# New written orders for all five queues of a two-layer decoder, with the identity matmuls in other places

## The chip, the cores and the metric

The kernel runs on one core of one Trainium2 chip. The metric is device time in microseconds (us), the median of three runs; lower is better. PE is TensorE, DVE is VectorE, ACT is ScalarE, POOL is GpSimd and SP is SyncE, whose queue issues the DMAs.

## The reference

x is 8 batches of 256 rows with 128 columns, the context 8 batches of 64 rows. Two layers of three blocks follow, each on a layer norm of x and added to x:

```python
x = x + L0_attn(norm(x))          # diagonal state-space mixer:      steps of layer "m"
x = x + L0_xattn(norm(x), ctx)    # cross attention, 16 heads of 8:   "x0"
x = x + L0_ffn(norm(x))           # attention, 16 heads of 4, then
                                  # 8 experts, the best 2 by softmax: "s0"
x = x + L1_attn(norm(x))          # attention with 4 key heads:       "s1"
x = x + L1_xattn(norm(x), ctx)    # rotary cross attention:           "x1"
x = x + L1_ffn(norm(x))           # 128 -> 512 -> gelu -> 128:        "f"
```

## The kernel before

Each batch is a list of some 150 steps made by `stream(b)`; a step is named here kind.layer.batch.part, so A.s0.3.7 is the eighth score step of layer s0 in batch 3. The context has short lists of its own (kind C, for a pair of batches). Up to four batches are in flight in the slots j = b % 4: batches 0 to 3 go first, then 4 to 7. The mixer is done for all eight batches at the start.

The kinds that the text speaks of, with the lines of the kernel:

- **T1**: moments of x on DVE (L1113 to L1117), 1/sqrt on POOL (L782 to L791), the normalised x on DVE (L1121), transposed on PE (L1495). T2, T3: projections (PE L1523, L1529). T4: one matmul group for all batches (L1542). T5: readout on PE (L1549) and gating on DVE (L1162 to L1167). T6: output projection on PE (L1555), added on DVE (L1173) to a base that POOL makes in four operations (L847 twice, L850, L852).
- **Z**: POOL clears the slot buffers that the early mixer of batches 4 to 7 borrowed (L832 to L841).
- **C.x0, C.x1**: context keys and values: part 0 on PE (L1563, L1566), DVE (L1194 to L1212) and POOL, which splits the keys in bf16 parts (L753 to L758); part 1 transposes them on PE (L1573) into kblk (DVE L1220).
- **P1, P2, P3**: moments and 1/sqrt as in T1; projection (PE L1583 or L1587, DVE L1235 and more); the split of q in three bf16 parts: ACT casts the first (L986), POOL makes the others (L826, L827, L829).
- **Q, K**: transposes of the split q and k (PE L1627, L1606), copied by DVE or ACT. **A**: scores for the row maxima (PE L1643 or L1648, DVE L1307 or L1310). **M**: transposed maxima, moved by a DMA on SP's queue into the q tile. **S**: scores again, exp on ACT (L1005). **V**: the values (L1685, L1694). **F1, F2, F3**: division, transposes, output projection; F3 has a base on POOL (L865).
- **R1, R2, R3**: router, gates and gate bias. **G, H**: the first matmul with gelu (PE L1747, ACT L1012) and the second (PE L1760) of experts or MLP. H.f ends a batch: its store is on SP's queue.

Nothing is scheduled at run time. The strings of `ORDER` say for each engine which list has the next step: a digit for a batch, a letter for the side steps of a batch (M, S, V, H and P4), w to z for a context pair. `schedule()` takes the next step of that list that uses the engine. The engines wait for one another by semaphores that count, and each works its own order strictly: a step that waits holds all that stand behind it. Some semaphores (stats_ready, rstd_ready, far_split_done) count in the order of the engine that raises them, so a consumer waits for all steps ahead of its own there.

A "+" in the string of PE puts one identity matmul, 128x512 in bf16 (L1485), ahead of the next step; `keep_busy` issues it into the bank that the step is about to fill, once that bank is free. Nobody reads its result.

All q splits are of POOL, by one line that the change leaves alone:

```python
    if s.kind == "P3":
        out = ("ACT", "POOL") if far_split(s) else ("DVE", "ACT")
```

Of the kernel before, what the change touches and what calls it, by code (L numbers as in the profile page):

```python
# [138 lines left out]
def engines(s):  # L139
# [18 lines left out]
    if s.kind == "R1":  # L158
# [6 lines left out]

ORDER = {
    "PE": (
        "02101324032541654763756w70+06+7402++312+++5ww670+++051x40++0+00a0++30+1aaaa++++1a+++aa101+++1010+0b0bab110+0b0"
        "20+b0000+200000a0w0b0b00aa0xaa2baaa1222aa++212c1aa1c++1cacaaa+1aa1+11aac11ab11a11101bcc0110bb10bbc011bb0b13ab0"
        "b103bb200aa2a202023003b33baad2b2baad3db2b2bc2b0b32dbd01++22d1d212200cd0013cc+00cc31c00cc310002cc21232121b11221"  # L170
        "231ccbbaab1003ccbbccbaabaa300cc00aa3c3a0c0cda33ac33aa23331aa3d2a1a32daa3a3d3d1d31aad11a11dd02dd020d112b3220112"
        "3022cccdb2212ccddccd1d0b11bddd11bb11ddbbbd0b0b013bbca32bb3b2b00ca3abbabb223a223x2b232322b32d1331cd1a2xadda1330"
        "d10302dccdccd2cc02c32120032dcc11122cc033cc3c3cb33c33c+c3c33c1d13bbc3ddbbdd332ddd33d2d3b3bdbd221d2d1dd1ddddd21d"
        "21312323c223+3cc1ccy3cc33c32+++d2++2d33ddd++++222d+y+++++dyd3++3+4342553433443e5455e544e+fee55ffzeeeff4++4f4f+"
        "4f4++55e54++++++4++4444+445444+++e544e4ee4e454ee4e54eef55ee5555ee5e5e+5fee5e5ee55ffe5f5f45f4ff54f7f44ff6ye6fff"
        "74fzfff47ff67447fh66744776hhe5eee4465hhg4eeeh54hge4h5576++5g445475447gg445454457fegfgffee7ee4gf57457f577h67e77"
        "ee67767+7fh4646ee4++4g4h4h4hh7f7ee6677hhh77h5e6e6e6e65h66ee6e66e7e7ghhe55gh+55h4h5hf5g5ghg55h4g5hg466ggf6h64g5"
        "h664ffhff667ggf7ff57g55g4g5g75ffgggfgg4447755ge5777f77hh7fh6eh4e6fhffh774feefhhf67fe67ehfef7+57667756756775647"
        "56476674g7hggg657g464574g55hghgh7hf675hhh776h7gh47fhh5f66ff66h+h6h66h6ff666fhgh6h5hh65g6g5hgg67ggg665gg76657gg"
        "75z7gg5gggggzgg7g77676h76+++667h+hh+h+++6+hh6+6hg76+gg7667gg++++++g+++g7g76++66776666"  # L180
    ),
    "DVE": (
        "23021560514473062741536707w06024123ww50657x40000a11003a11011100b0231100000000b200000000wx0202221c1112211111111"
        "c11011110011110a32aaa2223333aad2aa32222032d01222200001300100300222122b32232bbb00b4b3bb001300330033332331333333"
        "1111110220113021130ccccccc11111151000013ca22003322a2222222x312dd11dxd0d1200dd0d222321321122103333b33333311333b"
        "3233332212111223223c32231cy373332d22332dyy363343524443e545554f4ez55f444455544444444445444444554455555555555555"
        "45544y67z47e677h66777eee56e6hgeee445576444544444g744f7fff7f477f77767777676f446444447f7567767766665666677555555"
        "54555466664664667555475574445557ehhh6h4hh4ehh7676757777655774577744gggg47g557g55gg775f6776774566f6666666665665"
        "56576666777zz577767h66767h666g76667g77666676"
    ),  # L190
    "ACT": (
        "0210132435465767000aa11aa0000abb0202abbaaaa1aaa1aa1cca1aaa1aaaab01bc0c0bbbb00b0bb32b0b0032200002bbbb2ddbbbb0c1"
        "01dd120c3cccc113cc10cc111313c1aa11ccccaaaa3cacaccaad2a31ada2aa2d1aaddd1aa0dddd0222b20222d2b0122ddddbbddbbddbb3"
        "bbb32bb3bb2aacb3bb233b313313caa2103303cccc1c0c300ccd3c3ccccccc3dcbb2ddddddddbb2d12dd1dd2dddd131313cc3cc22dd222"
        "dd334453335eeffee44ff4545e454e5eeee5eeeeefeeeef5eeeeff4ff4ff4ff744f6ff6ff74ffff44445hh4544h54hge754554g755575e"
        "ggeeee745765h56e7he6ee6hhhhge6hhhee5eeh5ee6eegh45ghhhhgggf4hhgggfh4gh5ff7ffg47ff7ggggf7fgggg77677f777feeff6f77"
        "ff67fe6ef7h576654566645h76664644hhhh6hhghh6fhf6hhhhff65ghhhh5gg7gggg5gg75g75gggg7gggg666hh6hh7g7ggg76767666"
    ),
    "POOL": (
        "20153446775302610ww0641711050002x2211133220033331102002201x10140332211221333322y5334y55744644555z6747477666554"  # L200
        "447647755454566577z75766677666"
    ),
    "SP": (
        "waabbacacbbddccaadbdbaacxcbdbdc0c1dd2e3yfefeeffhhggeheghfgefehfhf4gg5hhgg76"
    ),
}

# [1633 lines left out]
```

## Time and profile before

| | |
|---|---|
| median of 3 runs (lowest, highest) | 713.21 us (711.94, 716.18) |
| the profiled execution: time, span | 713.38 us, 711.6 us |
| busy: PE, DVE, ACT, POOL | 606.1, 480.0, 440.5, 253.5 us |
| mean granted TensorE clock | 0.969 of full |

The profile is of one execution. Busy time is a union of instructions; a busy PE is not PE at its peak, since the ends of matmuls are modelled. A clock of 1 is 2.4 GHz, 0.5 is 1.2 GHz; a number between is a mean over the stretch.

### The profile page before, as it was taken

The numbers are of one execution on the slowest core, as the hardware profiler recorded it, in microseconds if no ns is written. First come the engines' busy times: TensorE is split into PE (matmuls) and PEld (weight loads), VectorE is DVE, ScalarE is ACT, GpSimd is POOL, SyncE is SP. The second block draws the span as 40 slices with busy tenths as digits, with TensorE's granted clock in tenths as the row PEclk, the third lists the DMA queues.
The fourth block names the chain that finished last, engine by engine and source line by source line (L and its number), as shares of the span: only waits on it lengthen the run. The fifth ranks groups of instructions, "written<-read, shape, count | busy, mean of one in ns | idle before, by whom it ended". The sixth has DMA issues, their size and how long they took to land.

```text
span 711.6 us, 13368 instructions
## 1 busy us (share of the span) xinstructions
PE 606.1 (85%) x5031; PEld 415.5 (58%) x5076; DVE 480.0 (67%) x1364; ACT 440.5 (62%) x876; POOL 253.5 (36%) x455
## 2 busy tenths in 40 slices
PE   4775778999999998989877778898999998999776
PEld 1554434586675765865545533586765576865544
DVE  6364586857877767777755567666698866877552
ACT  4610245877887678776634437767778878567433
POOL 5896954243132213250443253303332403321331
PEclk9897999999999999999999999999999999999999
DMA  6700000000000000000000000000000000000000
GB/s 209 271 0 8 1 1 2 1 2 2 1 2 2 1 2 1 9 2 3 9 8 9 17 1 2 2 1 1 2 1 3 2 1 1 2 11 1 9 2 15
DMA packets 11528, 11.05 MB, mean 16 GB/s; under 512 B 4008, under 2 KB 10568, under 8 KB 11208
## 3 DMA queue, kind: packets, MB, share of 16 engines
q1 hardware_dynamic: 11464, 10.20, 4.5%
q8 instruction: 40, 0.66, 0.4%
q14 instruction: 24, 0.20, 0.1%
HBM read 8.86 MB, written 1.07 MB: 14 GB/s over the span
## 4 chain that ended last, share of the span: by engine, by line
PE 53%; DVE 20%; POOL 15%; ACT 7%; issue 3%; DMA 1%; another core or an unknown queue 0%; ACTq 0%; DVEq 0%; POOLq 0%
PE psB L1747 9%; PE psA L1760 8%; PE psO L1694 6%; DVE negmax L1310 5%; PE psB L1668 5%; PE psA L1648 5%; PE psM L1627 3%; POOL qs L827 3%; ACT P L1005 2%; DVE negmax L1307 2%; POOL qs L829 2%; POOL spare L826 2%; DVE QT L1298 2%; POOL rstd L791 1%; PE psM L1720 1%
## 5 line engine op out<-in xcount | busy, mean ns | idle before, releaser
L1005 ACT ACTIVATE P<-psB 128x512 f32<-128x512 f32 x320 | 178.1, 598 | 70.9 <-PE psB L1662 34.6
L1310 DVE TENSOR_REDUCE negmax<-psA 128x2 bf16<-128x512 f32 x256 | 166.0, 689 | 37.1 <-PE psA L1648 22.7
L1668 PE MATMUL psB<-QT,kz_s 128*128 128x256 bf16 x512 | 90.9, 275 | 6.9 <-ACT P L1005 3.1
L1012 ACT ACTIVATE P<-psB,W 128x256 f32<-128x256 f32 x160 | 66.1, 471 | 32.1 <-PE psB L1747 28.6
L1648 PE MATMUL psA<-kz_s,QT 128*128 128x512 bf16 x211 | 75.7, 386 | 10.0 <-DVE negmax L1310 4.9
L1694 PE MATMUL psO<-P,vp 128*32 128x256 f32 x1024 | 69.0, 389 | 1.7 <-ACT P L1005 1.6
L1747 PE MATMUL psB<-xnT,w 128*128 128x256 f32 x256 | 66.1, 390 | 0.1
L1760 PE MATMUL psA<-w,P 128*128 128x128 f32 x512 | 65.8, 277 | 0.2
L1668 PEld LDWEIGHTS psB<-QT,kz_s 128*128 128x128 bf16 x512 | 40.8, 98 | 42.7 <-ACT P L1005 16.9
L784 POOL TENSOR_SCALAR veps<-mv 128x2 f32<-128x2 f32 x40 | 9.0, 226 | 155.0 <-DVE mv L1117 154.4
L1387 DVE SCALAR_TENSOR_TENSOR x<-psA,qf,x 128x128 f32<-128x128 f32 x128 | 38.8, 345 | 37.1 <-PE psA L1760 36.6
L1760 PEld LDWEIGHTS psA<-w,P 128*128 128x128 f32 x512 | 61.7, 192 | 2.1 <-issue 0.6
L1627 PE MATMUL psM<-identb,qs 128*128 128x128 bf16 x448 | 36.2, 222 | 20.9 <-POOL qs L829 20.7
L1307 DVE TENSOR_REDUCE negmax<-psA 128x8 bf16<-128x512 f32 x64 | 41.8, 682 | 15.3 <-PE psA L1643 15.1
L1747 PEld LDWEIGHTS psB<-xnT,w 128*128 128x128 f32 x256 | 46.5, 194 | 6.7 <-ACT P L1005 0.9
L1648 PEld LDWEIGHTS psA<-kz_s,QT 128*128 128x128 bf16 x256 | 24.4, 99 | 37.8 <-DVE negmax L1310 18.5
L946 ACT COPY xnT<-psM 128x256 f32<-128x256 f32 x40 | 14.9, 373 | 50.8 <-PE psM L1495 50.4
L1627 PEld LDWEIGHTS psM<-identb,qs 128*128 128x128 bf16 x448 | 28.5, 99 | 30.2 <-POOL qs L829 26.4
L1298 DVE COPY QT<-psM 128x1024 bf16<-128x1024 bf16 (+1 forms) x48 | 30.7, 641 | 21.7 <-PE psM L1627 21.6
L1694 PEld LDWEIGHTS psO<-P,vp 128*32 128x32 f32 x1024 | 27.4, 110 | 26.9 <-issue 10.2
L782 POOL TENSOR_SCALAR veps<-mv 128x2 f32<-128x2 f32 x16 | 3.1, 191 | 98.4 <-DVE mv L1117 97.8
L826 POOL TENSOR_TENSOR spare<-qf,qs 128x256 f32<-128x256 f32 (+1 forms) x32 | 19.8, 620 | 50.0 <-ACT qs L986 49.8
(252 smaller groups left out, 1205.4 us busy)
## 6 DMA issues: line engine op xcount, KB each, us to landing
P<-decay_rows SPq DMA_DIRECT2D x4, 512.0 KB, 5.9
w<-expert_w SPq DMA_DIRECT2D x2, 1024.0 KB, 10.0
x<-x SPq DMA_DIRECT2D x8, 128.0 KB, 5.4
QT<-spare SPq DMA_DIRECT2D x64, 4.0 KB
y<-base SPq DMA_DIRECT2D x8, 128.0 KB, 1.8
W<-weights SPq DMA_DIRECT2D x1, 940.0 KB, 6.5
rows<-bias_rows SPq DMA_DIRECT2D x1, 680.0 KB, 7.1
wc<-state_out SPq DMA_DIRECT2D x1, 512.0 KB, 9.0
```

What stands on the lines that cost most here:

```text
L1005: act.activation(P[:, p, :, :].rearrange("p a s -> p (a s)"), psB[:, s.u % B_BANKS, :], ACT.Exp, scale=LAYERS[s.L]["scale"]).then_inc(b_dr ...
L1012: ins = act.activation(P[:, p, f, :], psB[:, s.u % B_BANKS, f * S:f * S + S], ACT.Gelu, bias=bias[:, n:n + 1])
L1298: dve.tensor_copy(dst, src).then_inc(misc_drained[m], 1)
L1307: dve.tensor_reduce(maxima(s), ps.rearrange("p (m a c) -> p a m c", a=2, c=C), AX.X, ALU.max, negate=True).then_inc(a_drained[s.a % A_BANK ...
L1310: dve.tensor_reduce(maxima(s), ps.rearrange("p (h c) -> p h c", h=2), AX.X, ALU.max, negate=True).then_inc(a_drained[s.a % A_BANKS], 1)
L1387: ins = dve.scalar_tensor_tensor(x[s.b][:, t, :], ps[:, t * D:t * D + D], gate[j][:, t, s.q:s.q + 1], x[s.b][:, t, :], ALU.mult, ALU.add)
L1627: ins = pe.transpose(bf(m)[:, i * S + t * 128:i * S + t * 128 + 128], qs[L["W"]][previous(s, "P3", s.L).qset][:, h:h + HB, :], identb[:, :])
L1648: ins = pe.matmul(ps, QT[j][:, h // L["HB"], t * 128:t * 128 + 128], keys_of(s)[:, kv:kv + 2, :].rearrange("p h s -> p (h s)"), start=True ...
L1668: ins = pe.matmul(ps[:, i * S:i * S + S], keys_of(s)[:, kv + i, kc * 128:kc * 128 + 128], QT[j][:, h // L["HB"], :], start=True, stop=True)
L1694: ins = pe.matmul(psO[32 * c:32 * c + 32, s.o, u, :], vp[j][:, lo:lo + 32], P[:, sources[2 * kc + c // 2].p, c % 2, :], start=(half == 0 a ...
L1747: ins = pe.matmul(psB[:, s.u % B_BANKS, f * S:f * S + S], w[:, n * 128:n * 128 + 128], src[:, :], start=True, stop=True)
L1760: ins = pe.matmul(psA[:, s.a % A_BANKS, t * D:t * D + D], P[:, g.p, n % 2, t * 128:t * 128 + 128], w[:, k * D:k * D + D], start=(n == 0), ...
```

## The change

Only the strings of `ORDER` are other ones. The instructions, their shapes, the tiles and the semaphores are the same, but for the number of identity matmuls: 108 before, 67 after. Of its steps, PE has 606 of 1297 in other places, DVE 405 of 704, ACT 187 of 657, POOL 96 of 140 and SP 29 of 75. ACT changes as often between its exp steps (S, R1) and gelu steps (G), 45 times, at the same pairs of lists.

```diff
     "PE": (
-        "02101324032541654763756w70+06+7402++312+++5ww670+++051x40++0+00a0++30+1aaaa++++1a+++aa101+++1010+0b0bab110+0b0"
+        "1023105++4231450647362765w70+0++6405ww12351200+4x67++10+++000a7+003aaaa1aaa++10++11010+0b0+++++++b+++b11a+00b0"
...
     "DVE": (
-        "23021560514473062741536707w06024123ww50657x40000a11003a11011100b0231100000000b200000000wx0202221c1112211111111"
+        "320153760412541670423567w06005421ww132015x4706000a27003a11011100b011000b0000020000000w00x202221c11212111111c11"
...
     "POOL": (
-        "20153446775302610ww0641711050002x2211133220033331102002201x10140332211221333322y5334y55744644555z6747477666554"
-        "447647755454566577z75766677666"
+        "3012475160645w2370w014561702000x2211133122005333112300022x11640001331221221333322y334y5454454557z6744777666655"
+        "4474477555446655577z7766667676"
...
     "SP": (
-        "waabbacacbbddccaadbdbaacxcbdbdc0c1dd2e3yfefeeffhhggeheghfgefehfhf4gg5hhgg76"
+        "waabbacacbbddccaaddbbaacxcbdbdcc0ddyef1efee2ffhh3ggeheghfgefehfhfgghhgg7456"
```

The strings decoded, where the text follows them (before, then after; steps that stand alike on both sides are left out of the shorter rows):

```
POOL, opening
 - T1.m.2 T1.m.0 T1.m.1 T1.m.5 T1.m.3 T1.m.4 T6.m.4 T1.m.6 T1.m.7 T6.m.7 T6.m.5 T6.m.3 T6.m.0 T6.m.2 T6.m.6 T6.m.1
   P1.x0.0 C.x0.0 C.x1.0 P3.x0.0 Z.6 Z.4 P1.x0.1 Z.7 P3.x0.1 F3.x0.1 F3.x0.0 Z.5 P1.s0.0
 + T1.m.3 T1.m.0 T1.m.1 T1.m.2 T1.m.4 T1.m.7 T1.m.5 T6.m.1 T1.m.6 T6.m.0 T6.m.6 T6.m.4 T6.m.5 C.x0.0 T6.m.2 T6.m.3
   T6.m.7 P1.x0.0 C.x1.0 P3.x0.0 P1.x0.1 Z.4 Z.5 Z.6 P3.x0.1 Z.7 F3.x0.0 P1.x0.2 P1.s0.0
DVE, first eight moments (.0) and normalisations (.1) of T1
 - 2.0 3.0 0.0 | 2.1 1.0 5.0 6.0 0.1 5.1 1.1 4.0 4.1 7.0
 + 3.0 2.0 0.0 1.0 | 5.0 3.1 7.0 6.0 0.1 4.0 1.1 2.1 5.1 4.1
PE, after T4
 - T5.0 T5.6 T5.7 T5.4 T6.0 T5.2 T5.3 T5.1 T6.2 T5.5 C.x0.0.1 C.x1.0.0 T6.6 T6.7 P1.x0.0.1 P2.x0.0 T6.5 T6.1 C.x0.2.0 T6.4 Q.x0.0.0
 + T5.0 T5.6 T5.4 T6.0 T5.5 C.x0.0.1 C.x1.0.0 T5.1 T5.2 T5.3 T6.5 T6.1 T6.2 P1.x0.0.1 P2.x0.0 T6.4 C.x0.2.0 T6.6 T5.7 P1.x0.1.1 Q.x0.0.0
DVE, same stretch
 + C.x0.0.0 T5.0 T5.6 T6.0 P1.x0.0 T5.5 T5.4 T5.2 T5.1 C.x0.0.1 C.x1.0.0 T6.1 T5.3 T6.2 P2.x0.0
PE, later pieces
 - Q.x1.2.0 P1.f.1.1 V.s1.3.3                 + P1.f.1.1 V.s1.3.3 Q.x1.2.0
 - Q.x1.3.0 S.x1.2.2 S.x1.2.3                 + S.x1.2.2 S.x1.2.3 Q.x1.3.0
 - Q.x0.4.0 G.f.3.0                           + G.f.3.0 Q.x0.4.0
 - Q.x0.7.0 S.s0.5.14 S.s0.5.15 Q.x0.6.0      + S.s0.5.14 Q.x0.6.0 S.s0.5.15 Q.x0.7.0
 - P4.s1.4 P2.s1.4 V.x0.7.1 R1.s0.5           + R1.s0.5 P2.s1.4 V.x0.7.1 P4.s1.4
ACT
 - G.f.3.1 P3.x0.5                            + P3.x0.5 G.f.3.1
identity matmuls on PE, by their place in PE's order (before, after)
   up to A.s0.1.0: 36, 30   from there to H.f of batch 0: 3, 5   from there to Q.s0.5.1: 39, 12
   from there to A.x1.7.1: 8, 10   to the end: 22, 10
```

The bar in DVE's row is where it stops for the decay rows (`store_rows`, L1076), before its first step that is not a moment of batches 0 to 3.

## Rows read from the trace of the kernel before

**Rows 1.** The page: busy time of each engine; the chain by engine.
```profile
PE 606.1 (85%) x5031; PEld 415.5 (58%) x5076; DVE 480.0 (67%) x1364; ACT 440.5 (62%) x876; POOL 253.5 (36%) x455
PE 53%; DVE 20%; POOL 15%; ACT 7%; issue 3%; DMA 1%; another core or an unknown queue 0%; ACTq 0%; DVEq 0%; POOLq 0%
```

**Rows 2.** Windows: stretch, its length, busy us (instructions) of each engine, granted clock, DMA.
```profile
40.00:60.00 20.00, 9.62 (x71) 6.20 (x62) 10.53 (x32) 0.37 (x1) 18.95 (x25) 0.84 0.00 0
...
95.90:111.00 15.10, 11.79 (x78) 5.56 (x82) 14.12 (x29) 7.27 (x12) 9.03 (x14) 0.93 0.01 2
...
400.00:420.00 20.00, 16.01 (x116) 9.07 (x118) 10.24 (x35) 9.37 (x19) 8.65 (x17) 0.91 0.01 1
```

**Rows 3.** Timeline of POOL, opening: start, us, line, operation [idle before, its end].
```profile
16.61 0.19 POOL L782 TENSOR_SCALAR veps<-mv 128x2 f32<-128x2 f32 x1 [4.27 <-DVE mv L1117]
...
24.87 1.65 POOL L847 TENSOR_SCALAR kz_s<-x,mv,rstd 128x128 f32<-128x128 f32 x2
...
28.22 0.19 POOL L782 TENSOR_SCALAR veps<-mv 128x2 f32<-128x2 f32 x1
...
32.41 1.65 POOL L847 TENSOR_SCALAR kz_s<-x,mv,rstd 128x128 f32<-128x128 f32 x2
...
49.15 2.40 POOL L847 TENSOR_SCALAR kz_s<-x,mv,rstd 128x128 f32<-128x128 f32 x2
...
56.67 0.23 POOL L784 TENSOR_SCALAR veps<-mv 128x2 f32<-128x2 f32 x1
...
57.67 0.83 POOL L753 TENSOR_TENSOR kw<-ckf,zero 128x384 bf16<-128x384 f32 x1
...
68.46 0.67 POOL L826 TENSOR_TENSOR spare<-qf,qs 128x256 f32<-128x256 f32 x1 [1.42 <-ACT qs L986]
...
70.31 0.67 POOL L829 TENSOR_TENSOR qs<-spare,qs 128x256 bf16<-128x256 f32 x1
```

**Rows 4.** Timeline of PE, opening.
```profile
51.87 0.59 PE L1549 MATMUL psB<-QT,wc 128*128 128x256 f32 x2
60.18 1.03 PE L1573 MATMUL psM<-identb,kw 128*128 128x128 bf16 x8 [7.72 <-POOL kw L758]
```

**Rows 5.** Timeline of DVE, opening.
```profile
14.41 0.69 DVE L1076 COPY QT<-psB 128x512 f32<-128x512 f32 x1 [1.63 <-PE psB L1419]
...
45.78 0.29 DVE L1200 TENSOR_TENSOR ckf<-psM,rows 128x128 f32<-128x128 f32 x1
...
61.25 1.78 DVE L1220 COPY kblk<-psM 64x512 bf16<-64x512 bf16 x4 [7.60 <-PE psM L1573]
```

**Rows 6.** Waits: who waited for whom, us in total, times, longest us.
```profile
PE psM L1627 <- POOL qs L829: 20.7, 17, 2.1
```

**Rows 7.** Timeline of PE: two runs of identity matmuls.
```profile
416.19 2.77 PE L1485 MATMUL psM<-identb 128*128 128x512 bf16 x6
...
690.49 1.47 PE L1485 MATMUL psB<-identb 128*128 128x512 bf16 x6
```

**Rows 8.** Timeline of PE, between the two halves of the batches.
```profile
345.42 0.62 PE L1627 MATMUL psM<-identb,qs 128*128 128x128 bf16 x8 [1.86 <-POOL qs L829]
...
359.60 0.62 PE L1627 MATMUL psM<-identb,qs 128*128 128x128 bf16 x8 [1.81 <-POOL qs L829]
...
387.64 0.62 PE L1627 MATMUL psM<-identb,qs 128*128 128x128 bf16 x8 [1.33 <-POOL qs L829]
388.09 3.62 PE L1747 MATMUL psB<-xnT,fw 128*128 128x256 f32 x8
```

**Rows 9.** Timelines of ACT and POOL, same place.
```profile
392.47 0.83 ACT L986 CAST qs<-qf 128x768 bf16<-128x768 f32 x1
...
393.38 0.67 POOL L826 TENSOR_TENSOR spare<-qf,qs 128x256 f32<-128x256 f32 x1 [4.19 <-ACT qs L986]
```

**Rows 10.** Timeline of PE, second half of the batches.
```profile
463.65 0.62 PE L1627 MATMUL psM<-identb,qs 128*128 128x128 bf16 x8 [2.05 <-POOL qs L829]
...
492.21 0.44 PE L1495 MATMUL psM<-W,qf 128*128 128x128 f32 x2 [2.68 <-DVE qf L1369]
```

More of the change, by code:

```diff
@@ L167 @@
     "PE": (
-        "02101324032541654763756w70+06+7402++312+++5ww670+++051x40++0+00a0++30+1aaaa++++1a+++aa101+++1010+0b0bab110+0b0"
-        "20+b0000+200000a0w0b0b00aa0xaa2baaa1222aa++212c1aa1c++1cacaaa+1aa1+11aac11ab11a11101bcc0110bb10bbc011bb0b13ab0"
-        "b103bb200aa2a202023003b33baad2b2baad3db2b2bc2b0b32dbd01++22d1d212200cd0013cc+00cc31c00cc310002cc21232121b11221"
-        "231ccbbaab1003ccbbccbaabaa300cc00aa3c3a0c0cda33ac33aa23331aa3d2a1a32daa3a3d3d1d31aad11a11dd02dd020d112b3220112"
@@ L172 @@
[L172 to L180, printed above, removed]
+        "1023105++4231450647362765w70+0++6405ww12351200+4x67++10+++000a7+003aaaa1aaa++10++11010+0b0+++++++b+++b11a+00b0"
@@ new lines @@
+        "0b020002000bbw00+a000baa0a0x0a2aaa222a12ca11aa11ccaaca+2a1a1aa11ac1b1a11a111c0cb11010bb10b1b10cbb1ba03b1b0032b"
+        "b002a2002aa23003b33baad2bbaadd23bb22bcb2b03dbd0122dd1212220d0c01+3cc00cc3++010c31c00cc00c1221b132211221a2231bb"
+        "ccab1003ccbbccbaabaa300cc00aa3c3a0c0cda33ac33aa23331aa3d2a1a23daa3a13dd3d3a1ad11a11+20dddd11020d2b32321120cc02"
+        "2db22cc12ccddcd1d1b1bdd1d0b1b1d1dbbbd00bb013bbca032bb32bb30caabb+bab22322ba32x23232232b33c1dd1daxa1d2a1330d103"
+        "02dccdccd2ccc20322001231cdc1122cc033cc++3c3cb33c33cc3c3c31d1bbc33ddbbdd332ddd33dd233bbdd2b21d2d1dd1dd+ddd1d213"
@@ new lines @@
+        "221323c3223+cc1ccycc+3c3332d223++d3ddd222+yddyd334342553343443e54++555e4fe4eezff5+5eeeff4+4ff44f455e5444444454"
+        "444e544ee44ee4544ee5e4ee55ee555f5eeee555efee55ee55ffe5ff+455f4ff54f7f44ff6y6f7ff4ef4zffff6f744777fh4666477h5he"
+        "eee46ghh544eeeh54hg54he675+++5g4455474gg4745445454feffgg7fee74fee4g5577f577h67e77+6e7e7677f46he46e44ghh444hh7f"
+        "7ee6767hhh+7h7e6e56e6e566eh6e6e6e67e7ghhe55gh55h4h5hf5g5ghgh554g5g6h4g66gfh46g5h646fhff667fggf7ff557gg54g7g55f"
+        "fgggfgg444757ge55777fh7h776fhh4ee6hffhf477feehhf67fe76ffehf++7567e6775675766457764577664g7hggg66g4577445hg55hg"
@@ L181 @@
+        "gh7h765h77hh67fhh4gf7fhh566ff66hh6h6h6f6f666fhgh6h5hh6g5gh5gg+667ggg76gg5676576gg75+zgg5gggggzgg7g776++76h66+7"
+        "6+h+h7hh+++6hh66hg++76gg7667gggg7g7666776666"
     ),
     "DVE": (
-        "23021560514473062741536707w06024123ww50657x40000a11003a11011100b0231100000000b200000000wx0202221c1112211111111"
-        "c11011110011110a32aaa2223333aad2aa32222032d01222200001300100300222122b32232bbb00b4b3bb001300330033332331333333"
-        "1111110220113021130ccccccc11111151000013ca22003322a2222222x312dd11dxd0d1200dd0d222321321122103333b33333311333b"
@@ L186 @@
[L186 to L189, printed above, removed]
+        "320153760412541670423567w06005421ww132015x4706000a27003a11011100b011000b0000020000000w00x202221c11212111111c11"
@@ new lines @@
+        "1101113011101105a3222aaa23333aad2aa2322032d012222200013001000300212b22222323bbb00bb3bb300100330033733233313331"
+        "33111112020113311200cccccc6c1111111000013ca223030222a22222223x1dd4x1d1d0d1200dd0d2222312311221033333b333331133"
+        "33b233332212111232223c3232cy133332d22332dyy33343524443e545554f4ez55f444455544444444445444444554455555555555554"
+        "55544y674z67e77h76677ee65eeg6heee45457445644447444g4fff77ff477f77767777676f446444447f5767677766656666677555554"
+        "5555564664666466755547557444555e7hh6hh4hh4ehh776675777775654777547g4ggg4g5775g55gg7756776f774566f6666666665655"
@@ L190 @@
+        "67566676767zz577767h66677h666g76667g77666676"
     ),
     "ACT": (
[L192 to L195, printed above, removed]
@@ L196 @@
-        "ggeeee745765h56e7he6ee6hhhhge6hhhee5eeh5ee6eegh45ghhhhgggf4hhgggfh4gh5ff7ffg47ff7ggggf7fgggg77677f777feeff6f77"
-        "ff67fe6ef7h576654566645h76664644hhhh6hhghh6fhf6hhhhff65ghhhh5gg7gggg5gg75g75gggg7gggg666hh6hh7g7ggg76767666"
+        "13021045234567670001aa1aa0000bba0202bbaa1aaaaaa1aa1cc1aaaa1aaaab01bc0c0bbbb00bb0bb320b3020002002bbbb2ddbbbbc01"
+        "0d11d20c3cc1cc31c1ccc0113111ac3a11ccccaaaa3cacaccdaa2a31ada2aa1d2aaddd1aa0dddd2022b2202220d2b12ddddbbddbbddbb3"
+        "bbb32bb3bb2aa3cbbb233b331c331aa2103303cccc1cc0030cc3dc3ccccccccd3bb2dddddddd2bbd12dd1dd2dddd131313cc3cc22dd222"
@@ L198 @@
+        "dd334453353eeffee44ff4545e454e5eeee5eeeeeeeeef5feeeeff4ff4ff4ff744f6f6f4ff7ffff45444hh4544h54hg574e554g75555eg"
+        "g7ee47ee576h556ee76heegh6hhhe6hhhee5ee5heeee6gh45ghhhhgggh4fghggfh4gh5f7fff4g7ff7ggggff7gggg777f67777fee6fff77"
+        "f67feff7h65e76654656465667h66444hhhh6hh6hhgffh6hhhhff65ghhhh5gg7gggg7gg557g5gggg7gggg666hh6hh7g7ggg76767666"
     ),
     "POOL": (
-        "20153446775302610ww0641711050002x2211133220033331102002201x10140332211221333322y5334y55744644555z6747477666554"
```

## The prediction

> **What bounds the kernel now.** I read the page first: PE is busy 85% of the span, and half of the chain that ended last is PE's [rows 1]. So the kernel as a whole is PE's, but a change of order can only remove time in which PE has nothing to do, and that is not spread evenly. The windows come next: from 40 to 60 us PE is busy 9.62 of 20 us and POOL 18.95; from 95.9 to 111 it is DVE, with 14.12 of 15.10; from 400 to 420, where the first four batches end and the last four begin, no engine is full [rows 2]. The timelines then show who is late. In the opening POOL works through the bases of eight batches (T6) before it splits the first context keys, and PE and DVE both stand still for it, 7.72 and 7.60 us [rows 3 to 5]. In the view of the waits the largest cause on PE's side is the split of q on POOL: 17 waits, 20.7 us, at the transposes of Q [rows 6].
>
> The sum is made against the profiled execution, 713.38 us, which lies 0.17 us above the median of the runs.
>
> **The opening, POOL's order.** The end to watch is that of P3.x0.0 on POOL, since Q.x0.0.0 and all attention hang on it: 70.31 + 0.67 = 70.98 us now [rows 3]. The new order of POOL worked out:
>
> - POOL's fifth T1 (batch 4) counts on the last of the eight moments, as the semaphore counts in DVE's order. DVE passes the decay rows at 14.41 + 0.69 = 15.10 [rows 5]. Then come the gain multiply, four moments and two normalisations. Before, the gain, one normalisation and one moment stood between 15.10 and POOL's start at 16.61 [rows 3]; so a moment or a normalisation is some 0.6 us, and POOL starts at about 19.2. Its first four T1 lie in the gap of 4.27 us that it has now [rows 3].
> - Four T1: two take 32.41 - 28.22 = 4.19 [rows 3], so 8.4, to 27.6.
> - Eight T6 took (28.22 - 24.87) + (56.67 - 32.41) = 27.6, 3.45 each [rows 3]. Five stand ahead of C.x0.0: to 44.9. They wait for nothing but 1/sqrt of the same engine.
> - C.x0.0 splits in 60.18 - 57.67 less a few hundredths, 2.46 [rows 3, 4]: to 47.3, where it was 60.13. Its keys come from DVE, at 46.1 before [rows 5]; the new order puts that step ahead of T5.0, so they are there in time.
> - Three T6, 10.4, and P1.x0.0, 1.0: to 58.7. C.x1.0, half as wide, takes at most the same 2.46: to 61.1. P3.x0.0 takes 70.98 - 68.46 = 2.52 [rows 3]: to 63.6.
>
> That is 7.4 us earlier. What must fit under it: PE, released at 47.3, does C.x0.0.1 (1.03 [rows 4]), C.x1.0.0 and two T5, some 3 us, before DVE gets T5.1. DVE then does T5.2, T5.1, the four copies (1.78 [rows 5]), C.x1.0, T6.1, T5.3, T6.2 and P2.x0.0: 21 instructions beside the copies, at 10.53 / 32 = 0.33 each [rows 2], 8.7 in all. So q is at ACT at about 59.0 and cast (0.83 [rows 9]) at 59.9, just under POOL's 61.1. If that cover is gone, each us of DVE there costs one. From P3.x0.0 to P3.x0.1 POOL has the same work on both sides (three Z and a P1), so the lead stays. The reductions of A.s0.0, from 96 to 111, are bound by DVE at 94% [rows 2]: they move as a block, and that C.x1.0.1 now stands ahead of four of them on PE I count at nothing, hidden by DVE. F3.x0.0's base on POOL now comes after the fourth Z: it is ready at about the time that F3 needs it, 0 to 0.5 us.
>
> Bounds: none of the lead, if DVE's part is 7.4 us longer than I think; and 9.5, if C.x1.0 takes half as long as C.x0.0 and DVE's moments come at 18. I take 7.4, since POOL's rows carry nearly all of it.
>
> POOL's pairs of L847 take 1.65 us where DVE stands still and 2.40 while DVE gates T5 [rows 3]. The Trainium skill, in "SBUF — State Buffer" (Who interferes with whom), says that a VectorE instruction with two SBUF inputs and a GpSimd instruction that reads SBUF block each other. By that rule the three T6 that now run under T5 and the context copies would each pay that 0.75 more, some 2.3 us, and the opening would give 5.1. By the rows, one such pair is in my mean of 3.45 already, so the sum goes by the mean.
>
> **Between the halves, PE's order.** Four waits lie one after another.
>
> - Q.x1.2.0 waits 1.86 for POOL [rows 8]; P1.f.1.1 and V.s1.3.3, two transposes and 16 matmuls whose inputs are ready, now go ahead of it. At most 1.9, at least 0: I take 1.0.
> - Q.x1.3.0 waits 1.81 [rows 8]; only two S, four matmuls, go ahead: between 0 and 1.8, nearer 0: 0.4.
> - Q.x0.4.0 waits 1.33, and behind it stood G.f.3, which ran at half clock, 3.62 us [rows 8]. Its gelus stood ahead of the cast of P3.x0.5 on ACT, and POOL idled 4.19 us for that cast [rows 9]. Now the first half of G.f.3 goes ahead of Q, and the cast ahead of the second gelu. From 0.8 (one gelu step) to 4.19: I take 2.5.
> - Identity matmuls: 39 to 12 in this stretch. One costs (1.47 - 0.38) / 5 = 0.22 at full clock, twice that at half [rows 7]. All on the path: 27 x 0.22 = 5.9; all inside waits: 0. The six that took 2.77 stood between K.s0.4 and Q.s0.4.0, and end after q is split [rows 7]; many others stand where PE waits anyway. I take 2.0.
>
> Together 5.9. Each of these places is followed within some 2 us by a wait for DVE, ACT or a DMA, which shows itself when PE comes earlier. I halve it: 3.0, with 0 and 8 as bounds.
>
> **The second half.** Q.x0.7.0 waits 2.05 [rows 10] while x0.6's q, split first, is ready; Q.x0.6.0 and an S go ahead: 0.7. R2.s0.5 waits 2.68 for the gates [rows 10]; R1.s0.5 goes three steps earlier on PE, but P2.s1.4 then stands inside its chain on DVE: 1.0. The last 50 us lose 12 identity matmuls, all where PE waits for q or the maxima, hidden: 0. The other exchanges of S, A, G and H inside the two plateaus I put at 0, between -4 and +4: PE has some work at hand there whichever order it takes. SP's stores of batches 1 to 5 move behind other transfers; F3.x0.5 on POOL reads a buffer freed by one of them, with several steps before its sum is wanted: 0. ACT changes its tables as often as before: 0.
>
> **Sum.** 7.4 + 3.0 + 1.7 = 12.1, so 713.38 - 12.1 = 701.3, and 701.1 beside the median. I predict 701 us.
>
> **The rivals.**
>
> - *The opening alone.* The later waits only change their names: 713.2 - 7.4 = 705.8, or 709 if DVE's steps take 3 of it. For it: each later gain hangs on one wait of 1 to 3 us. Against it: the orders move just those steps that waited.
> - *All of it.* The 5.9 between the halves counts whole, and the plateaus give 3 too: 713.2 - 7.4 - 5.9 - 1.7 - 3 = 695.
> - *No change.* The lead is lost again on DVE before 111 us: four moments and the copies stand elsewhere in its order, and if T5.2 and T5.1 hold C.x0.0.1's copies until POOL's old time, P3.x0.0 ends where it did: 713.
> - *Slower: the clock.* PE was granted 0.84 from 40 to 60 and 0.91 from 400 to 420, after stretches in which it stood idle [rows 2], and at half clock its six identity matmuls took 2.77 for 1.47 [rows 7]. With 41 fewer of them, PE is idle more between the halves and at the end. The Trainium skill, in "TensorE: Matmul & The Clock Gate" (HAM oscillation — how this bites in real kernels), says that idle gaps bring the clock down and that the work after each gap starts at half rate; the trace agrees in its low windows. Half clock on 4 us of matmuls, as at G.f.3 [rows 8], costs 2 us. It decides from six such places more (12 us); with eight, the time is 717. Against it: the path in the opening is POOL's, and between the halves the gaps get shorter too.
>
> **How the numbers follow.** My forecast 0.46 (696 to 704.5), all of it 0.12 (689 to 696), the opening alone 0.25 (703 to 709.5), no change 0.10 (within 709.6 to 716.8), the clock 0.07 (above that). 0.5%, 3.6 us, is about what a measurement of this kernel can tell from no change. Faster: 0.46 + 0.12 + 0.25 = 0.83; the same 0.10; slower 0.07. From 690 to 710 lie 0.46, nearly all of the opening alone, most of "all of it" and a little of no change: 0.8.
>
> **What the changed profile would show.** POOL's P3.x0.0 ends at 62 to 65 us; PE's wait for kw (L1573) is gone or under 2 us and its transposes are at 46 to 49; K.s0.0 (L1606, now at 94.80) comes 6 to 9 us earlier. The waits of PE for qs come to 14 to 17 us instead of 20.7. P3.x0.5 follows P3.x0.4 on POOL with under 2 us of idle time. The granted clock is low in about as many windows as before. The prediction is wrong if DVE, not POOL, ends last at P2.x0.0; if the lead at K.s0.0 is there but gone at 335 us; or if the clock is halved over most of the stretch between the halves.

## The result, and the profile after

The new kernel takes 688.73 us (median of 4 runs, 688.0 to 690.7), the old one beside it 713.05: a ratio of 0.9656 [0.962, 0.9693], 24.3 us less. The forecast was 701 us with a range of 690 to 710: the direction was right, the gain is twice the forecast 12.1, and the median lies 1.3 us below the range. The profiled execution took 690.70 us (span 688.9).

The page of the kernel after (busy time; the chain by engine), for [rows 1]:

```profile
PE 602.7 (87%) x4989; PEld 415.6 (60%) x5035; DVE 477.1 (69%) x1364; ACT 439.5 (64%) x876; POOL 253.0 (37%) x455
...
PE 57%; DVE 23%; ACT 7%; POOL 6%; issue 3%; DMA 1%; another core or an unknown queue 1%; SPq 0%; ACTq 0%; DVEq 0%; POOLq 0%
```

POOL's share of the chain fell from 15% to 6%. The waits of PE for split q, for [rows 6]:

```profile
PE psM L1627 <- POOL qs L829: 4.1, 6, 1.3
```

From 20.7 us in 17 waits to 4.1 in 6; the forecast was 14 to 17. Where the time came from is best seen by a lead: the start of a step's first weight load on PE before, less that after.

| step on PE | before | after | lead |
|---|---|---|---|
| C.x0.0.1 | 60.18 | 46.22 | 14.0 |
| Q.x0.0.0 | 71.03 | 62.95 | 8.1 |
| K.s0.1.0 | 124.08 | 115.13 | 8.9 |
| A.x1.2.0 | 347.19 | 332.83 | 14.4 |
| Q.x1.3.0 | 359.60 | 343.88 | 15.7 |
| A.s0.4.4 | 422.21 | 403.76 | 18.5 |
| H.s0.5.0 | 502.88 | 480.51 | 22.4 |
| A.x1.7.1 | 670.33 | 645.17 | 25.2 |
| H.f.6.0 | 706.66 | 683.98 | 22.7 |

The opening gave 8.9 up to K.s0.1, the first plateau (K.s0.1 to A.x1.2) 5.4, the stretch between the halves 4.1, the second half 6.7 more, and the last 39 us took 2.5 back. Each trace is of one execution, so a lead holds the difference of the two clocks as well; the windows below show how much. The opening on POOL and PE, for [rows 3, 4]:

```profile
45.67 0.49 POOL L758 TENSOR_TENSOR kw<-kres,kw 128x128 bf16<-128x128 f32 x1
46.15 1.84 POOL L847 TENSOR_SCALAR base<-x,mv,rstd 128x128 f32<-128x128 f32 x2
...
59.19 0.31 POOL L758 TENSOR_TENSOR kw<-kres,kw 128x64 bf16<-128x64 f32 x1
60.37 0.67 POOL L826 TENSOR_TENSOR spare<-qf,qs 128x256 f32<-128x256 f32 x1 [0.86 <-ACT qs L986]
...
62.21 0.69 POOL L829 TENSOR_TENSOR qs<-spare,qs 128x256 bf16<-128x256 f32 x1
```

```profile
46.22 0.62 PE L1573 MATMUL psM<-identb,kw 128*128 128x128 bf16 x8 [1.30 <-POOL kw L758]
```

P3.x0.0 ends at 62.21 + 0.69 = 62.90 (63.6 forecast, 70.98 before), and PE's 7.72 us in front of the context keys are 1.30. POOL is done with C.x1.0 at 59.19 + 0.31 = 59.50 and then stands 0.86 us for the cast of q, which hangs on DVE's P2.x0.0: DVE, not POOL, ends last there. Then the places of [rows 8, 10], timeline of PE:

```profile
331.12 0.62 PE L1627 MATMUL psM<-identb,qs 128*128 128x128 bf16 x8
...
343.89 0.62 PE L1627 MATMUL psM<-identb,qs 128*128 128x128 bf16 x8
...
373.58 0.61 PE L1627 MATMUL psM<-identb,qs 128*128 128x128 bf16 x8
...
445.42 0.62 PE L1627 MATMUL psM<-identb,qs 128*128 128x128 bf16 x8
...
471.74 0.44 PE L1495 MATMUL psM<-W,qf 128*128 128x128 f32 x2 [1.19 <-DVE qf L1369]
```

No bracket stands behind Q.x1.2, Q.x1.3, Q.x0.4 and Q.x0.7 (the first four rows): the waits of their matmuls, 1.86, 1.81, 1.33 and 2.05 us, are gone, and R2.s0.5 waits 1.19 for 2.68. On POOL P3.x0.5 waits 1.30 us for its cast, for [rows 9]:

```profile
375.51 0.67 POOL L826 TENSOR_TENSOR spare<-qf,qs 128x256 f32<-128x256 f32 x1 [1.30 <-ACT qs L986]
```

Last the windows, of before and then of after: the plateau, the stretch between the halves up to A.s0.4.4, and the end from A.x1.7.1. After the length stand the busy times, then the granted clock.

```profile
124.08:347.19 223.11, 207.25 (x1796) 144.62 (x1818) 164.12 (x456) 166.57 (x331) 61.67 (x108) 0.99 0.01 2
347.19:422.21 75.02, 59.86 (x457) 39.69 (x455) 44.08 (x135) 34.19 (x60) 28.67 (x50) 0.93 0.04 10
...
670.33:706.66 36.33, 26.58 (x201) 16.87 (x199) 18.20 (x53) 13.65 (x27) 7.99 (x13) 0.98 0.02 5
```

```profile
115.13:332.83 217.70, 207.06 (x1807) 145.14 (x1830) 164.08 (x472) 167.83 (x334) 63.48 (x112) 1.00 0.01 2
332.83:403.76 70.93, 54.54 (x423) 38.43 (x422) 41.95 (x125) 32.43 (x59) 26.05 (x44) 0.88 0.03 7
...
645.17:683.98 38.81, 27.96 (x190) 17.70 (x188) 17.81 (x53) 13.66 (x27) 7.98 (x13) 0.87 0.04 12
```

In the plateau PE is as busy as before (207.06 us for 207.25) and idle 10.6 us for 15.9: the gain there is idle time. (Some matmul records are missing from each trace; with 1829 of them instead of 1807 the trace of new_late_identities, which has the same orders and identity matmuls there, shows 209.62 us, so the idle times are upper bounds.) In the other two the clock got worse.

How much of such a difference is the clock alone shows in runs that have the same orders in a stretch. First two_waits_alone (an experiment below), with the orders and identity matmuls of before from 347 us on; then identities_alone, with the old orders and the new identity matmuls, the plateau and the stretch between the halves:

```profile
347.22:418.72 71.50, 56.26 (x457) 37.69 (x454) 43.88 (x135) 34.20 (x60) 28.69 (x50) 0.99 0.04 11
666.62:705.05 38.43, 28.79 (x202) 18.18 (x200) 18.37 (x53) 13.76 (x27) 8.00 (x13) 0.91 0.02 4
```

```profile
123.65:345.34 221.69, 206.31 (x1799) 143.89 (x1821) 163.95 (x456) 166.50 (x331) 61.82 (x108) 1.00 0.01 2
345.34:419.94 74.60, 55.16 (x432) 38.38 (x429) 44.07 (x135) 34.40 (x60) 28.77 (x50) 0.89 0.04 10
```

Between the halves the old orders take 75.02 us at a clock of 0.93 and 71.50 at 0.99; the last stretch takes 36.33 at 0.98 and 38.43 at 0.91. With equal identity matmuls and nearly equal clocks the new orders give 221.69 - 217.70 = 4.0 us in the plateau and 74.60 - 70.93 = 3.7 between the halves.

### The profile page after: what moved, and what is told of

Read it like the earlier page. It is cut to its first block, busy times and chain, and to the rows that moved or that the text cites. A ratio compares the mean times of both kernels' runs of the same rounds, so it can differ in the third digit from the quotient of the medians.

```text
span 688.9 us, 13280 instructions
## 1 busy us (share of the span) xinstructions
PE 602.7 (87%) x4989; PEld 415.6 (60%) x5035; DVE 477.1 (69%) x1364; ACT 439.5 (64%) x876; POOL 253.0 (37%) x455
## 4 chain that ended last, share of the span: by engine, by line
PE 57%; DVE 23%; ACT 7%; POOL 6%; issue 3%; DMA 1%; another core or an unknown queue 1%; SPq 0%; ACTq 0%; DVEq 0%; POOLq 0%
PE psA L1760 10%; PE psB L1747 9%; PE psO L1694 6%; DVE negmax L1310 6%; PE psA L1648 5%; PE psB L1668 5%; ACT P L1005 3%; PE psM L1627 2%; PE psO L1685 2%; DVE negmax L1307 2%; PE psM L1704 2%; DVE QT L1298 2%; PE psM L1720 2%; PE psA L1643 2%; PE psB L1662 1%
## 5 line engine op out<-in xcount | busy, mean ns | idle before, releaser
L1747 PE MATMUL psB<-xnT,w 128*128 128x256 f32 x256 | 64.1, 383 | 0.0
L1387 DVE SCALAR_TENSOR_TENSOR x<-psA,qf,x 128x128 f32<-128x128 f32 x128 | 38.8, 345 | 25.1 <-PE psA L1760 24.3
L1648 PEld LDWEIGHTS psA<-kz_s,QT 128*128 128x128 bf16 x256 | 23.8, 98 | 39.0 <-DVE negmax L1310 22.4
L986 ACT CAST qs<-qf 128x768 bf16<-128x768 f32 (+1 forms) x32 | 24.1, 754 | 19.2 <-DVE qf L1235 8.3
```

The costliest lines, as they stand in the source:

```text
L1387: ins = dve.scalar_tensor_tensor(x[s.b][:, t, :], ps[:, t * D:t * D + D], gate[j][:, t, s.q:s.q + 1], x[s.b][:, t, :], ALU.mult, ALU.add)
L1648: ins = pe.matmul(ps, QT[j][:, h // L["HB"], t * 128:t * 128 + 128], keys_of(s)[:, kv:kv + 2, :].rearrange("p h s -> p (h s)"), start=True ...
L1747: ins = pe.matmul(psB[:, s.u % B_BANKS, f * S:f * S + S], w[:, n * 128:n * 128 + 128], src[:, :], start=True, stop=True)
```

## Experiments

Theory 1: each stretch's gain is waits of PE that the orders took away, and it stays. Against it: later stretches live off the opening's lead (A), the 41 fewer identity matmuls do it (B), moved Q steps alone do little (C). Each ratio, with its 95% interval, and each "us less" is to runs of the old kernel on the same chip; the medians of these lie between 712.7 and 713.7 us.

**One stretch new, the rest old.** Four kernels, with the new orders of all engines, and the identity matmuls that go with them, in one part or two:

```diff
 PE's steps    0..135 | 136..664 | 665..1296
-              old    | old      | old
+opening_alone new    | old      | old
+plateau_alone old    | new      | old
+second_half   old    | old      | new
+opening_and_plateau new | new   | old
```

> The new orders of all engines up to the end of the opening (PE's first 136 steps, DVE's 66, ACT's 53, POOL's 40, SP's 18), with the identity matmuls of that stretch; the old ones behind it. Theory 1 (each stretch's waits, once removed, stay removed; the stretches add up): 8 us less, the lead of Q.x0.0.0, so about 705. Rival A (the plateaus got faster only because the opening gave them slack, or the other way round): the lead of 8 us is eaten up behind 111 us, 709 or more, or grows to over 12, under 701.

> The old opening; the new orders of the first plateau up to about Q.x1.3 (PE's steps 136 to 664, DVE's 66 to 373, ACT's 53 to 340, POOL's 40 to 95, SP's 18 to 48); the old ones behind it. Theory 1: the 5.4 to 7.7 us that the lead grew there, so 705.5 to 708, with PE's waits for split q in the plateau (4.8 us before K.s0.1 to A.x1.2) under 1.5. Rival A: within 2 us of before.

> The old orders up to about Q.x0.4, the new ones from there to the end. Theory 1: the lead there grew from 14.3 to 22.7, so 7 to 9 us less, about 705. Rival A: under 3 us, since less work is late there.

> The new orders from the start to about Q.x1.3 (PE's steps 0 to 664 and the other engines' to the same place), the old ones behind it. Independent parts: 4.7 and 5.8 us less, 702 to 703. Theory E (the old first plateau gives away 2 us of an early opening, the new one does not): the lead of the new kernel at Q.x0.4, 14 us, less what the stretch behind takes, 698 to 700.

Measured: opening 708.92, 0.9953 [0.9928, 0.9978], 4.7 us less; plateau 707.84, 0.992 [0.9895, 0.9946], 5.8 less; second half 705.97, 0.99 [0.985, 0.995], 7.7 less; opening and plateau 696.09, 0.9771 [0.9732, 0.981], 16.6 less. The second half gives 7.7 by itself and 24.3 - 16.6 = 7.7 behind the rest: it doesn't live off the lead, so rival A falls there. The plateau and the second half came as theory 1 had it; the opening alone gave less than its 8 us, just under rival A's 709, and opening and plateau together gave more than either theory said, 6 us more than one by one. The waits of PE behind the new opening with old orders, from K.s0.0 to K.s0.1, show two that the new kernel has not:

```profile
PE psM L1573 <- DVE kblk L1220: 1.1, 1, 1.1
...
PE psM L1583 <- DVE spare L1301: 1.0, 1, 1.0
```

**The seam.** There PE was still in the new order and DVE in the old. The same two with a cut at one place:

```diff
-cut: PE 136, DVE 66,  ACT 53, POOL 40, SP 18
+cut: PE 156, DVE 117, ACT 66, POOL 40, SP 18
```

> As the run with the new opening alone, but the new orders go on to one place on all engines (PE's first 156 steps, DVE's 117, ACT's 66, POOL's 40, SP's 18), where the earlier cut let DVE go back to the old order 20 us ahead of PE. Seam theory (the 2 us that the earlier run lost behind 87 us, and the 6 us that opening and plateau gave beyond their sum, came from that cut): the lead at K.s0.1 is 9 us and stays, 8 to 9.5 us less, 703.5 to 705. Rival (the old plateau itself gives an early opening away): about the earlier 4.7, 707.5 to 709.

> The old orders up to the new cut, the new ones of the plateau from there to about Q.x1.3, the old ones behind. Seam theory: with the run above it sums to the 16.6 us of opening and plateau together, so 6.5 to 8.5 us less, 704 to 706.5, and none of it ahead of V.s0.2. Rival: again 5.8, 707 to 708.

Measured: opening 705.49, 0.9888 [0.9851, 0.9924], 7.6 less; plateau 706.32, 0.9899 [0.9866, 0.9932], 6.8 less. They sum to 14.4 of the 16.6; the 2.2 left is within the intervals (each some 2.6 us to a side). The seam made most of the gap: half an opening costs 3 us of it. The plateau came as the seam theory had it, the opening 0.5 us above its range.

**The opening without POOL's order.**

```diff
 opening_alone
-POOL: T1 x7, T6.1, T1.6, T6 x4, C.x0.0, T6 x3, ...
+POOL: as in the old kernel (eight T6 ahead of C.x0.0); identity matmuls too
```

> As the run with the new opening alone (PE, DVE, ACT, SP new up to 111 us), but POOL's order is the old one throughout. Theory 1 (POOL's order is the opening's gain): P3.x0.0 ends on POOL within 1 us of its old 70.98, no gain, 712 to 715. Rival: PE's and DVE's new orders carry part of it: P3.x0.0 ends 2 us or more earlier.

721.71 us, 1.0111 [1.0071, 1.0152]: not equal but 8.5 us slower than before, worse than either theory said. Waits and timeline of DVE, and POOL's end of P3.x0.0:

```profile
DVE spare L1164 <- PE psB L1549: 13.0, 1, 13.0
```

```profile
75.47 0.74 POOL L829 TENSOR_TENSOR qs<-spare,qs 128x256 bf16<-128x256 f32 x1
```

The new DVE order puts T5.2 and T5.1 ahead of the context copies, PE's puts them behind the transposes of C.x0.0, and those wait for POOL. Without POOL's part DVE stands 13.0 us, and P3.x0.0 ends at 76.21. So the new orders of PE, DVE and ACT are good only with POOL's. Whether POOL's order gives the gain without theirs was not run.

**The steps Q.** Only Q on PE goes to its new places (old kernel), back to the old ones (new kernel), or to the new ones beside a new opening (both cuts), or, behind the new opening and plateau, from Q.x0.4 on:

```diff
-Q.x1.2.0 P1.f.1.1 V.s1.3.3    Q.x1.3.0 S.x1.2.2 S.x1.2.3    Q.x0.4.0 G.f.3.0   ...
+P1.f.1.1 V.s1.3.3 Q.x1.2.0    S.x1.2.2 S.x1.2.3 Q.x1.3.0    G.f.3.0 Q.x0.4.0   ...
```

> The old orders and identity matmuls; only the transposes and scores of Q behind the opening (Q.x1.0 to Q.x1.3, Q.x0.4 to Q.x0.7, Q.x1.5) stand on PE where the new order has them, eight of them behind one to eight other steps. Theory 1 (PE's waits for split q are what the exchanges removed): the waits of PE at these steps fall from 10.9 to under 4 us, and the time by 4 to 8: 705 to 709. Rival C (the other exchanges of S, A, G, H on PE and of the casts on ACT carry it; a Q moved back only lets the wait stand elsewhere): under 2 us less, 711 or more.

> The new orders and identity matmuls; only the same steps Q on PE go back to their old places among the others. Theory 1: the waits for split q come back, 4 to 8 us more than the new kernel's 688.7: 693 to 697. Rival C: within 2 us of it, under 691.

> The new opening of all engines (to 111 us), the old orders behind it, and on PE the steps Q behind the opening at their new places. Independent parts: 4.7 and 3.7 us less, as each gave alone, so 704.5 to 705.5. Theory E (a moved Q pays its full 8.1 us, as in the new orders, once the opening lies early): 4.7 and 8.1, 700 to 701. What is left from here to the new kernel's 688.7 is then the other exchanges' and their meeting's with the rest.

> The opening to the wider cut, and the steps Q behind it at their new places on PE, all else old. Seam theory with theory 1: 9 us and the 3.7 to 8.1 of the moved Q, 696 to 701; what remains to 688.7 is the other exchanges'. Rival: 704 or more.

> As the run with opening and plateau new and the rest old (696.1), with the steps Q.x0.4 to Q.x0.7 and Q.x1.5 of the rest at their new places on PE too. Theory 1 (the waits for split q are most of the second half's 7.4 us): 4 to 6 us less, 690 to 692. Rival C (the chain of the gates at R2.s0.5 and the cast ahead of Q.x1.7 are): 1 to 3 less, 693 to 695.

| kernel | us | ratio to the old kernel | what the moves of Q gave |
|---|---|---|---|
| q_moves_alone | 709.54 | 0.9954 [0.9927, 0.998] | 3.7 |
| q_moved_back | 696.84 | 0.9759 [0.9715, 0.9803] | 8.1 (696.84 - 688.73) |
| opening_and_q | 706.69 | 0.9914 [0.9883, 0.9944] | 1.3 (6.0 - 4.7) |
| opening_wide_and_q | 703.11 | 0.9848 [0.981, 0.9886] | 2.4 (10.0 - 7.6) |
| first_half_and_late_q | 695.49 | 0.9744 [0.9705, 0.9783] | 1.0 (17.6 - 16.6) |

The moves of Q are worth 8.1 us among the new orders, as theory 1 had it, and 1 to 4, for all or the late ones of them, among old ones. Of these 3.7 and 8.1 are clear of noise; 1.3, 2.4 and 1.0 are differences of two ratios with intervals of 2 to 3 us to either side. Theory E fails, and theory 1 in its simple form.

Some of the 8.1 may be the clock. Between Q.x1.3 and Q.x0.5 q_moved_back took 37.77 us at 0.77 for 34.48 at 0.85, with PE busy 28.58 us for 26.18; old Q places with more identity matmuls there were not run. In the plateau, where the clock was 0.99 or 1.00, the old orders took 221.69 us (identities_alone), with only Q moved 221.61 (q_moves_alone), the new ones with Q at its old places 220.59 (q_moved_back), and all together 217.70: neither part gives much without the other.

The last run of the table shows two of the waits. Weight loads of Q.x0.7, of the second part of Q.x0.6, and of R2.s0.5 there:

```profile
445.88 0.45 PEld L1627 LDWEIGHTS psM<-identb,qs 128*128 128x128 bf16 x8 [1.26 <-POOL qs L829]
...
453.49 0.45 PEld L1627 LDWEIGHTS psM<-identb,qs 128*128 128x128 bf16 x8 [1.24 <-DVE QT L1298]
...
475.98 0.20 PEld L1495 LDWEIGHTS psM<-W,qf 128*128 128x128 f32 x2 [3.21 <-DVE qf L1369]
```

The wait at Q.x0.7 fell from 2.24 to 1.26 on its weight loads, and 1.24 us stand new at Q.x0.6, for a copy that DVE has in the old order. In the new kernel the two are 0.41 and 0; R2.s0.5 still waits what it did before (3.17), and 1.68 there.

**Single exchanges of the plateau; the gates.** Two steps of PE alone in the old kernel, shown here; and F1 to F3 and R1 to R3 of all four engines, beside opening_and_q:

```diff
-S.s0.3.4 S.s0.3.5 F1.s1.0.0 R1.s0.2.0      M.x1.0.1 A.s1.2.0 A.s1.2.1
+R1.s0.2.0 S.s0.3.4 S.s0.3.5 F1.s1.0.0      A.s1.2.0 A.s1.2.1 M.x1.0.1
```

> The old kernel with two exchanges of the plateau alone, on PE: the gate transposes R1.s0.2.0 go ahead of three steps, and the maxima transpose M.x1.0.1 behind two. Theory 1 (single exchanges take single waits away: R2.s0.2.0 waited 1.34 and M.x1.0.1 1.55, and 0.41 and 0.21 in the new kernel): both waits fall to those values, and the lead is 0.9 at H.s0.2.6 and 2.2 at G.s0.3.6, 710 to 712 in the end. Rival (exchanges pay only in company, as the late Q did): one wait or both stay, or stand again within ten steps, lead under 0.7 at G.s0.3.6.

> As the run with the new opening and the moved Q; behind the opening the steps of the feed-forward bases and gates (F1, F2, F3, R1, R2, R3) stand at their new places among the others too, on PE, DVE, ACT and POOL. Theory 1 (the gates' chain and POOL's bases released PE late, 2.68 us at R2.s0.5 and less elsewhere): 1 to 3 us less than that run. Rival F (only S, A, G and H, the bulk of PE's plateau, give the rest): within 1 us of it.

The two alone: 713.48, 1.0013 [0.9994, 1.0033], no change. M.x1.0.1's wait fell from 1.55 to 0.42, R2.s0.2.0's only from 1.34 to 1.19. So the rival had it. DVE's timeline, first of this run, then of the new kernel:

```profile
231.90 0.62 DVE L1327 TENSOR_TENSOR on<-psM,rden 128x64 f32<-128x64 f32 x4
232.43 0.16 DVE L1333 TENSOR_TENSOR lg<-psM,rows 128x16 f32<-128x16 f32 x1
```

```profile
221.10 0.17 DVE L1333 TENSOR_TENSOR lg<-psM,rows 128x16 f32<-128x16 f32 x1
...
221.98 0.62 DVE L1327 TENSOR_TENSOR on<-psM,rden 128x64 f32<-128x64 f32 x4
```

PE had the gates' transposes ready earlier, but DVE's old order does F1.s1.0 (L1327) first; the new one begins the gates (L1333) and does F1 behind. The gates beside opening_and_q: 714.30, 1.0023 [0.9994, 1.0052], that is 7.6 us more than opening_and_q's 706.69 and outside both theories: moved on all four engines, but with the old orders around them, these steps lose. At A.x1.2.0 that run is 9.2 us behind (350.87 for 341.63). Which of the plateau's other exchanges carry how much stays open.

**Identity matmuls.**

```diff
 identities_alone:        old orders, counts before the steps as in the new kernel (108 -> 67)
 new_with_old_identities: new orders, counts as in the old kernel (67 -> 108)
 new_late_identities:     new orders, new counts up to Q.x1.2, old counts from there to the end (106)
```

> The old orders of all steps, with the identity matmuls of the new kernel (67 for 108, each ahead of the same step as there). Theory 1 (the gain is in the orders): within 3 us of before, 710 to 716, rather slower as the clock falls more often. Rival B (the plateaus and the stretch between the halves gain from the 41 identity matmuls fewer): 5.9 to 9 us less, 704 to 707.

> The new orders of all steps, with the old kernel's 108 identity matmuls, each ahead of the same step as there. Theory D (identity matmuls stand in waits and hold up the clock; 67 of them are too few): the granted clock rises from 0.96 to 0.965 or more and the time falls by 2 to 5 us, 684 to 687. Theory 1's sum (they are on the path between the halves, 0.22 us each): 2 to 6 us more, 690 to 695.

> The new orders; the new kernel's identity matmuls up to Q.x1.2 on PE and the old kernel's from there to the end. Theory D (identities pay where PE stands idle, between the halves and at the end, and cost where it does not, in the plateau: by the stretches of the runs so far 3.0, 0.8, 0.7 and 1.5 us less and 0.3 more): 683 to 686. Rival G (what the clock gives between the halves is waited away behind it): 688 to 690.

Alone: 717.68, 1.0073 [1.0048, 1.0098], 4 us slower, at a mean clock of 0.948 for 0.969. Rival B falls, and the clock rival of the forecast is real, at 4 us for its 12 to 16. Old counts in the new orders: 689.04, 0.9645 [0.9607, 0.9683], as the new kernel, though the clock is 0.985: neither theory's range. Old counts only from Q.x1.3 on: 684.49 (683.67 to 685.4), 0.9609 [0.957, 0.9648], 4.2 us under the new kernel and the fastest of all, as theory D had it. Its windows between the halves and at the end, beside those of after above:

```profile
332.96:400.10 67.14, 54.04 (x449) 35.90 (x448) 42.21 (x125) 32.27 (x59) 26.05 (x44) 1.00 0.03 8
641.01:678.25 37.24, 27.95 (x202) 17.48 (x199) 17.92 (x53) 13.68 (x27) 7.98 (x13) 0.95 0.04 12
```

Between the halves 67.14 us at full clock for 70.93 at 0.88: more instructions on PE, and less time. At the end it is 37.24 for 38.81, but q_moved_back, with the same ten identity matmuls there as the new kernel, took 36.42 at 0.95, so the end shows nothing clear. Theory D's other half, that identity matmuls cost time in the plateau, is not shown: new_with_old_identities had fewer of them from K.s0.1 to Q.x1.2, 5 for 8, and took 219.30 us there at 0.99 for 217.70 at 1.00.

## Why the prediction fell short, by its own steps

| part | forecast | measured |
|---|---|---|
| opening | 7.4 | 7.6 (opening_wide) |
| behind it, up to Q.x1.3 | 0.7: half of 1.0 + 0.4, and 0 for the plateau | 6.8 alone, 9.0 beside the opening |
| from Q.x0.4 to the end | 4.0: half of 2.5 + 2.0, and 1.7 | 7.7 |

- **Right:** the size of the opening, and that it needs POOL's order: P3.x0.0 at 62.90 for 63.6, K.s0.0 7.3 us earlier (6 to 9), and without that order a loss. Also P3.x0.5 behind P3.x0.4, with 1.30 us of idle time for 4.19 [rows 9].
- **Right in size with luck:** the forecast had POOL end last in the opening, at 61.1, and the cast of q just under it, at 59.9. POOL was done at 59.50 and the cast at 60.3, so DVE's chain ended last by 0.86 us, and by 1.63 in opening_wide. That is a sign of being wrong that the prediction names ("if DVE, not POOL, ends last at P2.x0.0"). An earlier POOL and a later DVE nearly cancelled.
- **The step that failed:** "the other exchanges of S, A, G and H inside the two plateaus I put at 0 ... PE has some work at hand there whichever order it takes". PE's orders are strict: at hand is only the next step. The first plateau gave 6.8 us by itself and 9.0 beside the opening. The 15.9 us that PE stood idle in the first plateau could be read beforehand, 4.8 of it for split q. They were small waits (R2.s0.2 1.34, M.x1.0.1 1.55, Q.s1.1 0.73, on their weight loads; 0.41, 0.21, 0.21 after), and the new orders took a third. Of the rivals "all of it", with 3 us for the plateaus, came nearest.
- **Mis-sized:** the halving between the halves, since "each of these places is followed within some 2 us by a wait". With equal identity matmuls the new orders took 4.4 us from the stretch behind A.x1.2 (71.50 to 67.14, at 0.99 and 1.00), where the halved terms, 0.4 and 2.5, make 1.5. Putting Q back costs 5.7 us of the lead by Q.x0.5, some of it clock, and 2.5 more between Q.x0.7 and R2.s0.5, where I had 3.9, halved, and 0.7. The second half also shed small waits at K.s1.7 (0.97 to 0.12, with 0.41 ahead of the two identity matmuls that now stand in front of it), Q.s1.6 (1.20 to 0.32) and Q.x1.7 (1.78 to 0.64), none of which I had a term for.
- **The waits for split q** at 14 to 17 us came from four steps; but 11 of the 17 waits went.
- **Identity matmuls:** 2.0 between the halves as a gain had the wrong sign. Fewer of them there brought the clock to 0.88 and cost 3.8 us (70.93 for 67.14).
- **POOL beside DVE:** the pairs of L847 in the three T6 took 1.84 us at 46.15 and 1.99 at 49.65, beside the gating of T5, and 1.56 at 53.49, beside the context copies. A pair takes 1.57 where DVE stands still (at 42.16 before; the 1.65 of [rows 3] ran beside a normalisation), so 0.7 us more in all for the 2.3 that the prediction worked out. The mean of the rows was nearer: the three T6 took 10.5 us for 10.4. The Trainium skill ("SBUF — State Buffer", Who interferes with whom) says that a VectorE instruction with two SBUF inputs contends with a GpSimd instruction that reads SBUF. The trace agrees: the copies come from PSUM, and the pair beside them was not longer. So only two of the three T6 had it to pay, not all three as the prediction worked it out.

The bound of +4 on the plateaus was itself too small: with the 6.8 measured, the sum would have been 18, and 695 inside the range.

## What to carry to other kernels

In this kernel a wait in a strict order of five engines was worth its length only where the next waits behind it moved as well. So cost a reordering as one design per stretch, with the stretch's idle time on the bounding engine as the bound, and do not zero it because single moves would be eaten up. Steps moved on PE alone gave nothing (two_waits_alone) or 3.7 us (q_moves_alone); parts of the orders of several engines, without the rest, lost 7.6 and 8.5 us. Tune the filler matmuls afterwards, stretch by stretch, by the granted clock, and compare two traces only after looking at their clocks.

## What was not expected of the hardware

With 41 identity matmuls fewer, and nothing else changed, the old kernel was 4 us slower. Its end from A.x1.7.1 to H.f.6, with 10 for 22 of them, took 40.96 us at a clock of 0.83, for 36.33 at 0.98. That is 4.6 us for a dozen instructions whose result nobody reads, but of one execution each: with all 22 the same stretch took 38.43 at 0.91 in two_waits_alone, so 2.5 to 4.6.

The old kernel's own runs spread over 708.6 to 717.4 us, with mean clocks of 0.959 to 0.976. The small readings here rest on leads and waits in the traces, and these hold the clock of one execution: 3.5 us between the halves, 2.1 at the end.
